# Segment attention in four iterations: where the output projection, the MLP and the value projections stand, and which PSUM banks the last MLP uses

### Which function is being tuned?

```python
xn = rms_norm(x, attn_norm_w)
q, k, v = jnp.split(xn @ to_qkv_w, 3, axis=-1)      # 16 heads of 64
q, k = (rope(q), rope(k))
kf = jnp.concatenate([k_extra, pm, k], axis=2)      # 16 memory and 16 persistent keys ahead
vf = jnp.concatenate([v_extra, pm, v], axis=2)
scores = jnp.where(mask, jnp.einsum('bhid,bhjd->bhij', q, kf) * DH ** (-0.5), -1e+30)
probs = jax.nn.softmax(scores, axis=-1)
o = jnp.einsum('bhij,bhjd->bhid', probs, vf)
x = x + o.transpose(0, 2, 1, 3).reshape(b, n, HEADS * DH) @ to_out_w
h = rms_norm(x, ff_norm_w) @ ff_w1 + ff_b1
a, g = jnp.split(h, 2, axis=-1)
x = x + jax.nn.silu(g) * a @ ff_w2 + ff_b2
```

### Which lines change?

Only the second layer's order and one choice of banks change.

- `OUT`: the output projection of iteration i - 1 now stands at the head of steps 0 and 1 of iteration i, behind all scores of iteration i. The last iteration's stands behind its loop.
- `LATE_VALUES`: all eight value projections of iterations 1 to 3 stand in steps 0, 1 and 2, and none among the scores; ScalarE's copies likewise.
- `NORM_AT`, `HT_AT`, `UP_AT`, `DOWN_AT`, `ROW_AT`: the MLP of iteration i - 1 is later: the norm in steps 2 to 5 for 0 to 3, the transposes in 7 for 4, the up pairs in 8, 10 and 12 for 5, 8 and 11, the down projection in 14 for 13.
- `up_banks`: in the tail the three up pairs have banks of their own (0 to 5) and no longer wait for `up_ready`.

```diff
-            HT_AT, UP_AT, DOWN_AT, OUT = 4, (5, 8, 11), 13, {14: (0, 1), 15: (2, 3)}
-            LATE_VALUES = {0: ((2, 0), (2, 1)), 1: ((3, 0), (3, 1))}
-            ROW_AT, Y_AT = 5, 15
+            NORM_AT, HT_AT, UP_AT, DOWN_AT, OUT = (2, 3, 4, 5), 7, (8, 10, 12), 14, {0: (0, 1), 1: (2, 3)}
+            LATE_VALUES = {0: ((0, 0), (0, 1), (1, 0)), 1: ((1, 1), (2, 0), (2, 1)), 2: ((3, 0), (3, 1))}
+            ROW_AT, Y_AT = 6, 15
...
+            def up_banks(i, m):
+
+                return (banks[2 * m], banks[2 * m + 1]) if i == NIT - 1 else (banks[6], banks[7])
...
-                        else:
+                        elif i < NIT - 1:
                             wait("up_ready", m)
-                        nc.tensor.matmul(banks[6], w_up1[:, m, :], h_t[:], start=True, stop=True)
-                        nc.tensor.matmul(banks[7], w_up1[:, 3 + m, :], h_t[:], start=True, stop=True
+                        up, gate = up_banks(i, m)
+                        nc.tensor.matmul(up, w_up1[:, m, :], h_t[:], start=True, stop=True)
+                        nc.tensor.matmul(gate, w_up1[:, 3 + m, :], h_t[:], start=True, stop=True
                                          ).then_inc(R["up_done"], 1)
...
                                 scores(i, half, u)
-                                if i > 0 and half == 0:
-                                    values1(i, u // 2, u % 2)
                         for n in range(16):
+                            for u in OUT.get(n, ()) if i > 0 else ():
+                                out(i - 1, u)
                             if i + 1 < NIT:
                                 projected(i + 1, n)
...
                                 mlp(i - 1, n)
-                            for u in OUT.get(n, ()):
-                                out(i, u)
+                    for u in range(U):
+                        out(NIT - 1, u)
                     for n in range(16):
                         mlp(NIT - 1, n)
...
                         wait = waiter3(act, i)
-                        for u in range(U if i > 0 else 0):
-                            values1(i, u // 2, u % 2)
```

More of the change, by code:

```diff
@@ L1531, in mlp @@
                             wait("up_done", m + 1)
-                            nc.scalar.activation(gate_e[:, m, :], banks[7], ACT.Tanh,
+                            nc.scalar.activation(gate_e[:, m, :], up_banks(i, m)[1], ACT.Tanh,
                                                  bias=half_gate_b[:, m:m + 1], scale=0.5).then_inc(R["gate_tanh"], 1)
@@ L1616, in mlp_normed @@
                         ms, rstd, tmp = ms1[:, 0, :], ms1[:, 1, :], ms1[:, 2, :]
-                        if n == 0:
+                        if n == NORM_AT[0]:
                             wait("out_done", U)
@@ L1624, in mlp_normed @@
                             link(ins)
-                        if n == 1:
+                        if n == NORM_AT[1]:
                             for u in range(U):
@@ L1630, in mlp_normed @@
                             link(nc.vector.tensor_tensor(ms, ms, mv1[:, :, 1], ALU.add))
-                        if n == 2:
+                        if n == NORM_AT[2]:
                             rsqrt(ve, link, rstd, ms, tmp, EPS1)
-                        if n == 3:
+                        if n == NORM_AT[3]:
                             for u in range(U):
@@ L1644, in mlp @@
                             wait("gate_half", m + 1)
-                            link(nc.vector.scalar_tensor_tensor(g, banks[7], cols1[:, 6 + m:7 + m], g, ALU.add, ALU.mult))
-                            nc.vector.scalar_tensor_tensor(g, banks[6], cols1[:, 3 + m:4 + m], g, ALU.add,
+                            up, gate = up_banks(i, m)
+                            link(nc.vector.scalar_tensor_tensor(g, gate, cols1[:, 6 + m:7 + m], g, ALU.add, ALU.mult))
+                            nc.vector.scalar_tensor_tensor(g, up, cols1[:, 3 + m:4 + m], g, ALU.add,
                                                            ALU.mult).then_inc(R["up_ready"], 1)
```

### Where does the old version spend its time?

The page is one execution under the profiler, slowest core; times in us unless marked ns, Lnnn a source line. Parts: engine busy times, 40 slices in busy tenths (PEclk is TensorE's granted clock), DMA queues, the critical chain, the costliest instruction groups (busy, mean ns, idle before and its releaser), DMA issues. The chain is left out here.

```text
span 1286.5 us, 38132 instructions
## 1 busy us (share of the span) xinstructions
PE 1132.0 (88%) x15980; PEld 763.2 (59%) x15980; DVE 910.0 (71%) x1730; ACT 752.4 (58%) x1077; POOL 836.1 (65%) x1235
## 2 busy tenths in 40 slices
PE   2888879999999999999999999997476988879875
PEld 1565645666666666666666666664334755647562
DVE  5788757787878878787887878766457476574722
ACT  1333466777777777777777777776333363352731
POOL 2687387878878787887878788740068966476400
PEclk9999888999999999999999999999998998989895
DMA  7200042222323232232322223110000000000000
GB/s 172 79 2 1 25 134 89 96 88 92 107 67 119 74 102 96 78 121 66 107 89 97 86 93 106 39 62 14 18 0 2 2 2 1 9 1 9 2 8 7
DMA packets 70407, 75.99 MB, mean 59 GB/s; under 512 B 21309, under 2 KB 64957, under 8 KB 70109
## 3 DMA queue, kind: packets, MB, share of 16 engines
q1 hardware_dynamic: 70236, 73.57, 18.2%
HBM read 32.89 MB, written 0.92 MB: 26 GB/s over the span
## 5 line engine op out<-in xcount | busy, mean ns | idle before, releaser
L1096 DVE TENSOR_REDUCE tops_sb<-ps_b 112x2 f32<-112x1000 f32 x378 | 453.2, 1199 | 153.1 <-PE ps_b L865 150.8
L1018 ACT ACTIVATE probs_sb<-ps_a 128x896 f32<-128x896 f32 x352 | 322.6, 916 | 118.5 <-PE ps_a L832 118.5
L823 PE MATMUL ps_d<-probs_sb,values_sb 128*32 128x112 f32 x6144 | 227.2, 265 | 1.0 <-ACT probs_sb L1018 1.0
L865 PE MATMUL ps_b<-keys_sb,queries_sb 64*112 64x500 f16 x756 | 161.2, 417 | 16.5 <-DVE tops_sb L1096 9.2
L226 POOL TENSOR_SCALAR context_sb<-context_sb,ln_sb 125x128 f32<-125x128 f32 x384 | 167.2, 451 | 7.7 <-POOL ln_sb L244 7.6
L823 PEld LDWEIGHTS ps_d<-probs_sb,values_sb 128*32 128x32 f32 x6144 | 134.3, 109 | 40.2 <-issue 6.8
L832 PEld LDWEIGHTS ps_a<-queries_sb,keys_sb 64*128 64x128 f16 x3072 | 125.0, 102 | 50.2 <-ACT probs_sb L1018 9.0
L832 PE MATMUL ps_a<-queries_sb,keys_sb 64*128 64x112 f16 x3072 | 140.7, 210 | 6.2 <-ACT probs_sb L1018 6.0
L904 PE MATMUL ps_c<-xs_t_sb,w_kv_sb 128*128 128x200 f32 (+1 forms) x384 | 124.4, 421 | 0.0
L913 PE MATMUL ps_c<-w_kv_sb,xs_t_sb 128*128 128x128 f32 x768 | 119.2, 292 | 1.1 <-ACT k_rows_sb L1035 1.0
L752 POOL TENSOR_TENSOR k_split_sb<-k_rows_sb,k_split_sb 128x500 f16<-128x500 f32 x96 | 108.8, 1133 | 8.0
(11 more groups left out here) (246 smaller groups left out, 1916.5 us busy)
## 6 DMA issues: line engine op xcount, KB each, us to landing
keys_sb<-k_split_sb SPq DMA_DIRECT2D x288, 125.0 KB, 2.3
context_sb<-in_ctx SPq DMA_DIRECT2D x32, 750.0 KB
queries_sb<-q_split_sb SPq DMA_DIRECT2D x24, 112.0 KB, 5.7
keys_sb<-in_ones SPq DMA_DIRECT2D x3, 375.0 KB, 3.3
w_qk_sb<-in_w_qkv SPq DMA_DIRECT2D x1, 1024.0 KB, 11.1
queries_sb<-shift_sb SPq DMA_DIRECT2D x64, 1.8 KB
x_all_sb<-in_x SPq DMA_DIRECT2D x2, 448.0 KB
queries_sb<-in_zeros SPq DMA_DIRECT2D x8, 112.0 KB, 5.7
```

The lines of the kernel that those rows point to most:

```text
L823: last = nc.tensor.matmul(o_bank[32 * (g % 4):32 * (g % 4) + 32, 112 * (g // 4):112 * (g // 4) + 112], values[r][:, k, g, :], probs[k % 2] ...
L865: last = nc.tensor.matmul(scan_of(b + d, n)[0:2 * T, 512 * e:512 * e + 500], queries_of(b + d, e, g), keys[(r + d) % 3][64 * e:64 * e + 64 ...
L1018: nc.scalar.activation(probs[s % 2][:].rearrange("p (e n) -> p e n", e=2), halves(ps_a[:, :]), ACT.Exp).then_inc(Q["probs_ready"], 1)
L1096: nc.vector.tensor_reduce(tops[(b + d) % 2][:, :, n // 3, n % 3], scan_of(b + d, n)[0:2 * T, :].rearrange("p (e n) -> p e n", e=2)[:, :, 0 ...
```

### How fast was the old version?

| | |
|---|---|
| device time, median of 3 runs | 1289.56 us (1285.85 to 1290.84) |
| the profiled execution, its own time | 1288.46 us |
| its span, first to last instruction | 1286.5 us |
| TensorE busy | 1132.0 us (88%) |
| VectorE busy | 910.0 us (71%) |
| ScalarE busy | 752.4 us (58%) |
| GpSimd busy | 836.1 us (65%) |
| mean granted TensorE clock over the span | 0.949 |

### What did the forecast say?

No engine is full: TensorE's work, its waits and a falling clock bound the kernel. Terms -6.9 - 9.0 + 10.3 - 9.0 = -14.6 us take the 1289.56 median to 1275.0; range 1266 to 1284.

### Faster or slower?

Run time went down by 1.0%.

The changed kernel takes 1277.1 us (median of 5 runs, 1274.18 to 1278.58); before, beside it, 1289.79 (5 runs, 1285.85 to 1292.49). The ratio is 0.9899, 95% interval 0.9875 to 0.9923: 12.7 us less, where 14.6 were forecast. The profiled execution took 1275.77 us.

What follows compares the result with a forecast made beforehand.

Steps and rivals of the forecast that it cites:

- Iteration 0 to 1: With outputs gone from around slice 15's projection, iteration 1's first second-half score maximum on VectorE comes 6.9 us earlier.
- T to t: First mask matmul to VectorE's first second-half maximum, iterations 2 and 3: 7.3 us for 9.03, without value projections between.
- Rival 4: The clock falls in the scores; each of three iterations loses about 2 us, giving 1281; chance 0.11.
- t to the next T: First second-half maximum to next iteration's first mask matmul, iterations 1 and 2: TensorE's ledger gives 2.8 us less each.
- 3.3 + 1.6 + 1.2 new: New TensorE waits per iteration: 3.3 us for ScalarE's value copies, 1.6 for the norm, 1.2 for slice 15's read.
- the 2.8 of slow clock: TensorE's work behind the normed rows' wait runs at a low clock, costing 2.8 us; the ledger counts it as gone.
- the bound of 0: No gain from t to the next T, if the norm is late by 4 us or clock falls behind ScalarE waits.
- The mechanism of the 5.8 us wait: TensorE's wait for VectorE's normed rows before the MLP's transposes falls to 1.6 us: transposes stand three steps later.
- Last iteration: t to the outputs' end, 10.3 us longer: first weighted step 8.3 later, up pairs' waits 2.0; bounds +8 and +13.
- Tail: After the outputs, up pairs no longer wait for banks 6 and 7 (6.3 us) and the clock rises: -9.0 us.
- the bound of 9.8: Largest tail gain: 6.3 us of waits gone and the clock rising after 4.6 us of work.
- Rival 5: Slower: the first weighted step, 8.3 us later, delays every iteration; +7.4 us, 1297; chance 0.08.

Runs made afterwards that it cites:

- e3: Changed kernel with the output projections back at the end of each iteration's loop, ahead of the next scores; 1279.53 us, ratio 0.9909 to the kernel before.
- e6: Changed kernel leaving out, in iterations 1 to 3, ScalarE's value copies for one of each pair's two sequences; 1268.02 us, ratio 0.9838 to the kernel before.
- e7: Kernel before with the tail's own banks and the later MLP alone, outputs and value projections where they were; 1272.24 us, ratio 0.9871 to the kernel before.
- e5: Changed kernel with the MLP moved forward: norm in steps 1 to 4, transposes 5, up pairs 6, 9, 12; 1274.83 us, ratio 0.9891.
- e8: Changed kernel with four of eight value projections back among the scores in the last iteration only; 1272.92 us, ratio 0.9876 to the kernel before.
- e1: Kernel before with one edit, the tail's up pairs in banks of their own; 1278.13 us, ratio 0.9907 to the kernel before.
- e2: Changed kernel with four of eight value projections back among the scores of iterations 1 to 3; 1262.24 us, ratio 0.9778 to the kernel before.
- e4: Changed kernel with four value projections and copies early, in steps 13 to 15 of the loop ahead, four in steps 0 and 1; 1258.03 us, ratio 0.9734.
- e9: Changed kernel with all eight value projections and copies early, in steps 12 to 15 of the loop ahead; 1259.65 us, ratio 0.9769 to the kernel before.
- e10: e9 with the last iteration's outputs in bank 1, ahead of the second and third up pairs and the down projection; 1256.44 us, ratio 0.9736.
- e11: e4 with the last iteration's outputs in bank 1, ahead of the second and third up pairs and the down projection; 1249.66 us, ratio 0.9679.

### Why was the prediction right, and where it was off?

- **Iteration 0 to 1, -6.9.** Right: T 4.95 nearer and T to t 1.99 shorter, 6.94. e3, with the outputs back, returns T to 61.08.
- **T to t, -1.7 each.** 7.12 for 9.03, so -1.91. Rival 4 (the clock falls in the scores) did not come: in iterations 1 to 3 a score step takes 0.74, though TensorE waits 0.2 to 0.7 between most steps (granted clock 1.00 from 1027.4 to 1038.3). Nor is the 1.25 of the earlier trace rows fixed by its place: in after, iteration 0's scores come behind the same wait of 2.51, and the same step takes 0.74. The Trainium skill (TensorE: Matmul & The Clock Gate, "A second HAM failure mode: psum-queue depth-cycling") tells of a kernel in which small idle gaps between groups of matmuls make the clock swing; in these scores it did not.
- **t to the next T, -2.8 each.** Mis-sized: -1.57 and -1.54. The ledger's waits were right in sum: idle time fell by 4.2, where 3.6 was foreseen (9.7 of waits gone, 3.3 + 1.6 + 1.2 new). What failed is the step that took "the 2.8 of slow clock" as gone. Busy time should have risen by 3.6 - 2.8 = 0.8 and rose by 2.6. The clock falls twice, behind the 1.79 and 1.39 waits (3.3 us in all), where before it lost 2.8 behind the 5.8 us wait and 1.7 at the down projection, which the ledger had not counted: a gain of 1.2 for 2.8. With it the busy time should rise by 2.4, which leaves 0.2. A fall behind the two ScalarE waits was named as the bound of 0; one came, behind the second of them. In e6, where that wait is 0.8, there is one fall less.
- **The mechanism of the 5.8 us wait.** It went to 1.39, for 1.6 foreseen, and the reason given (the transposes move three steps, the norm two) is enough by itself: e7, the table alone, has 1.2 and 1.4. What the prediction did not see is that another reason stood beside it: e5, with the transposes two steps forward again, has 1.9, since TensorE comes late to them anyway.
- **Last iteration, +10.3.** Measured +10.2: weighted step at t + 25.53 (25.8 foreseen), waits of two up pairs 1.23 and 1.09 (1.0 each), the 3.10 and 4.57 unchanged. e8 and e6 show the cause.
- **Tail, -9.0.** Measured -10.0, 0.2 past the bound of 9.8; e1 shows that it needs the banks alone. The clock rose in the second pair and the rest of the pairs was at the upper level.
- **Sum.** -6.9 - 2 * 1.9 - 3.1 + 10.2 - 10.0 = -13.6, layer 2's -13.67, against -14.6. The 1.0 over is 2.5 too much in t to T, less 0.4 too little in T to t and 1.0 in the tail.

Rival 5's time did not come, for the reason that the prediction gave against it: the outputs and most of the 5.8 us wait had gone from behind the first weighted step. But its mechanism was real. The delay did reach the next T, and kept iterations 1 and 2 from gaining what e2 and e4 show was there, 5.5 and 6.9 each. The forecast asked whether the order gains, and not what it forgoes.

### What carries over to other kernels?

Before work is moved out of a stretch in which its engine waits for another, count what it costs there beside its length (here 1.9 us for 3.6), and look where the engine that must finish it (here ScalarE's copies) has idle time: four early and four late (e4) took 20.6 us off layer 2 against all late, all early (e9) 14.5. Ask of a delay what it is set against: a step that comes 8.6 us later looked free in iterations 1 and 2 because 7.3 us of work and a wait had left from behind it, yet most of it could be had back. The last iteration has no next slices to fill its waits, so it may want an order of its own (e10 and e11, 6.8 us). And book the clock with each wait: a wait that shrinks from 5.8 to two of 1.4 to 1.8 us gives its length back, but not all of its slow clock.
